# Four reorderings around the attention loop of a decoder layer, and stacked gate weights

### Which function is being tuned?

```python
x = layernorm(x + autocorrelation(x))
# cross-attention: 32 heads; bias has one 128x128 block a head
score = softmax(where(mask, q @ k.T + bias, -inf)); attn = score @ v
x = layernorm(x + hidden + attn @ w_out.T)
# feed-forward
logits = x @ gate_w                       # 512 -> 8
top2 = sum(top_k(logits, 2))
shared = relu(x @ up_w) ** 2 @ down_w     # 512 -> 1024 -> 512
routed = ((x @ fc1_w) @ expert_w * top2) @ fc2_w
x = layernorm(x + layernorm(shared + routed) * gamma + beta)
```

### Which lines change?

At the entrance of attention, GpSimd makes the bias tile of unit 1 before the low values of unit 0, and TensorE projects the queries of unit 3 between the transposes and the attention of unit 0, where it did so after the scores of unit 2. (The projection of unit 4 is written in another place, and stays between the scores of unit 3 and the transposes of unit 2.) At the joint, `outputs` can do one head of a pair; the first head's products of the last two units are put ahead of and between the first transposes. GpSimd waits for the last probabilities before it splits UP[3] and no longer after, and splits FC2 after two powers. VectorE puts `x2(1)` behind the last attended parts. For the logits, high and low gate weights lie side by side, 16 columns; one matmul with both by the high rows replaces two. Sixteen rows of logit parts are then copied, and a matmul with two stacked 8x8 identities turns and adds them.

```diff
             k_lo(1, 1)
+            bias_and_mask(1, 0, 1)
             v_lo(0, 0)
-            bias_and_mask(1, 0, 1)
             v_lo(1, 1)
...
                         split_low(UP[2])
+                        pool.wait_ge(s_probs_ready, units)
                         split_low(UP[3])
-                        pool.wait_ge(s_probs_ready, units)
                         split_low(FC1)
                         split_low(EXPERT)
...
-                        split_low(FC2)
...
-            for tile in range(HB):
-                y_power(tile)
+            y_power(0)
+            y_power(1)
+            split_low(FC2)
+            y_power(2)
+            y_power(3)
...
                         x2(0)
-                        x2(1)
                         attended_rest(n, j)
                         attended(n, j)
+                        x2(1)
...
-            def outputs(o, g, first_tile, which=range(2)):
+            def outputs(o, g, first_tile, which=range(2), heads=range(2)):
...
-                if due(4 * g + 2 + 2 * hf):
-                    pe.wait_ge(s_a_lo, 4 * g + 2 + 2 * hf)
+                if due(4 * g + 2 * hf + heads[-1] + 1):
+                    pe.wait_ge(s_a_lo, 4 * g + 2 * hf + heads[-1] + 1)
...
-                    for hp in range(2):
+                    for hp in heads:
...
-                    if front and not (is_first(g) and j == 0):
+                    if front and not (is_first(g) and j < 3):
                         project(n + 2, *after(g, j, 2), psQ)
...
+                    if is_first(g) and j == 0:
+                        project(3, 0, 3, psQ)
                     attend(n, g, j)
                     if front:
                         scores(n + 2)
+                    if is_first(g) and j == 1:
+                        project(4, *after(g, j, 3), psQ)
...
                 for c in range(DC):
-                    last = mm3(banks[2][0:NE, :], lambda i: gate[i][:, c, :],
-                               lambda i: xn[i][:, c, half_cols(hf)], c == 0, c == DC - 1)
-                last.then_inc(s_lg_mm, 1)
+                    both_parts = gate[:, c].rearrange("p i n -> p (i n)")
+                    if c < DC - 1:
+                        mm(banks[2][0:2 * NE, :], both_parts, xn[0][:, c, half_cols(hf)], start=c == 0, stop=False)
+                    mm(banks[2][0:NE, :], gate[:, c, 0], xn[1][:, c, half_cols(hf)], start=False, stop=False)
+                mm(banks[2][0:2 * NE, :], both_parts, xn[0][:, c, half_cols(hf)], start=False, stop=True
+                   ).then_inc(s_lg_mm, 1)
...
-                    last = nc.tensor.transpose(banks[3][:, b * NE:(b + 1) * NE],
-                                               flat(rest)[0:NE, tile_cols(b)], ident[0:NE, 0:NE])
+                    last = mm(banks[3][:, b * NE:(b + 1) * NE], flat(rest)[0:2 * NE, tile_cols(b)], both[:, :],
+                              start=True, stop=True)
...
+            outputs(units - 2, PAIRS - 1, 4, (0, 1), (0,))
             x2_transposes(0)
+            outputs(units - 1, PAIRS - 1, 6, (0,), (0,))
             x2_transposes(1)
-            outputs(units - 2, PAIRS - 1, 4)
+            outputs(units - 2, PAIRS - 1, 4, (0, 1), (1,))
+            outputs(units - 1, PAIRS - 1, 6, (0,), (1,))
             x2_transposes(2)
-            outputs(units - 1, PAIRS - 1, 6, (0,))
+            outputs(units - 1, PAIRS - 1, 6, (1,))
             x2_transposes(3)
-            outputs(units - 1, PAIRS - 1, 6, (1,))
             fuse()
```

More of the change, by code:

```diff
@@ L99, in build @@
         vd = nc.dram_tensor("v_blocks", (4 * PAIRS, P, HALF), F32, kind="Internal").ap()
-        gate = hilo("gate", [P, DC, NE])
+        gate = sb("gate", [P, DC, 2, NE], F32R)
+        both = sb("both", [2 * NE, NE])
         lg8 = sb("lg8", [P, B, 8])
@@ L474, in ffn_slot, with gate_rows @@
             return 2 + k % 2 if k in UP else k % SLOTS
+        def gate_rows(slot):
+            return raw[:, slot, LC * LAT:GX].rearrange("p (c n) -> p c n", c=DC)
         def ffn_landed(k):
@@ L876, in pair_pool @@
                         pool.wait_ge(s_gate_hi, 1)
-                        nc.gpsimd.tensor_tensor(flat(gate[1]), raw[:, ffn_slot(EXPERT), LC * LAT:GX], flat(gate[0]),
+                        nc.gpsimd.tensor_tensor(gate[:, :, 1], gate_rows(ffn_slot(EXPERT)), gate[:, :, 0],
                                                 ALU.subtract).then_inc(s_gate_lo, 1)
-                        split_low(FC2)
             def split_low(k):
@@ L1237, in ffn_hi @@
                 if k == EXPERT:
-                    copy_hi(flat(gate[0]), raw[:, slot, LC * LAT:GX]).then_inc(s_gate_hi, 1)
+                    copy_hi(gate[:, :, 0], gate_rows(slot)).then_inc(s_gate_hi, 1)
             def attended_hi(n, before, j):
@@ L1332, in logits_copy @@
                     act.wait_ge(s_lg_turned, hf)
-                a.activation(flat(rest)[0:NE, :], banks[2][0:NE, :], ACT.Copy).then_inc(s_lg_copied, 1)
+                a.activation(flat(rest)[0:2 * NE, :], banks[2][0:2 * NE, :], ACT.Copy).then_inc(s_lg_copied, 1)
             def routed_scale(hf, b):
@@ L1645, in _ @@
             t_sums(0)
+            dve.wait_ge(s_consts, 5)
+            v.tensor_tensor(both[:, :], ident[0:2 * NE, 0:NE], ident[0:2 * NE, NE:2 * NE], ALU.add)
             ctx_lo(2)
@@ L2037, in outputs @@
                         pe.wait_ge(s_o_add, 2 * o + (i - 1))
-                    for hp in range(2):
+                    for hp in heads:
                         last = mm3(out_banks(o)[i][:, :], lambda i_: at[i_][:, hf, hp, lt], lambda i_: wo_of(g)[i_][:, hp, :],
                                    hp == 0, hp == 1)
-                    last.then_inc(s_o_mm, 1)
+                    if heads[-1] == 1:
+                        last.then_inc(s_o_mm, 1)
             warm_up()
```

### What does the profiler show before the change?

The page is one execution under the profiler, slowest core; times in us unless marked ns, Lnnn a source line. Parts: engine busy times, 40 slices in busy tenths (PEclk is TensorE's granted clock), DMA queues, the critical chain, the costliest instruction groups (busy, mean ns, idle before and its releaser), DMA issues.

```text
span 1015.4 us, 18524 instructions
## 1 busy us (share of the span) xinstructions
PE 989.4 (97%) x5652; PEld 860.8 (85%) x5652; DVE 714.0 (70%) x1709; ACT 518.0 (51%) x1276; POOL 554.8 (55%) x505
## 2 busy tenths in 40 slices
PE   9999999999999988999999999999999999899996
PEld 8888788799999977888888888888888888678785
DVE  6768676675556647887878787878787878742526
ACT  7745444432222227656566656666666666444160
POOL 0345867454445438766666666765666666741113
PEclk9999999999999998999999999999999999899999
DMA  7543445363444346323332333332333413300011
GB/s 269 177 156 125 156 161 178 129 228 137 170 153 167 122 144 213 94 88 106 115 120 89 100 103 118 106 113 85 107 106 106 129 46 113 107 1 1 1 42 41
DMA packets 57585, 119.81 MB, mean 118 GB/s; under 512 B 7232, under 2 KB 11328, under 8 KB 57536
## 3 DMA queue, kind: packets, MB, share of 16 engines
q1 hardware_dynamic: 57536, 119.19, 35.3%
HBM read 83.51 MB, written 35.65 MB: 117 GB/s over the span
## 4 chain that ended last, share of the span: by engine, by line
PE 74%; DVE 3%; POOL 2%; issue 1%; ACT 0%; POOLq 0%; DVEq 0%; ACTq 0%
PE psum L1842 20%; PE psum L1844 20%; PE psum L1843 20%; PE psum L1848 8%; PE psum L1849 3%; PE psum L2008 3%; POOL stat L915 0%; PE psum L2102 0%; POOL wvq_lo L883 0%; DVE st L1752 0%; DVE smx L1750 0%; DVE pt L1388 0%; POOL mix L883 0%; DVE acc L1769 0%; DVE esum L1493 0%
## 5 line engine op out<-in xcount | busy, mean ns | idle before, releaser
L1842 PE MATMUL psum<-mix,av_hi 128*128 128x256 f32 (+1 forms) x496 | 171.8, 346 | 0.0
L707 POOL TENSOR_TENSOR mix<-kf,mix 128x512 fp32r<-128x512 f32 x64 | 83.1, 1299 | 161.1 <-ACT mix L964 161.1
L1842 PE MATMUL psum<-xn_lo,ext_hi 128*128 128x512 f32 x256 | 104.2, 407 | 0.0
L1178 ACT ACTIVATE smx<-smx,nmin 128x128 f32<-128x128 f32 x256 | 99.2, 393 | 4.8 <-DVE nmin L1486 4.8
L1842 PEld LDWEIGHTS psum<-mix,av_hi 128*128 128x128 f32 x496 | 94.3, 190 | 7.5
L1844 PE MATMUL psum<-xn_hi,ext_hi 128*128 128x512 f32 x256 | 100.6, 393 | 0.0
L1843 PE MATMUL psum<-xn_hi,ext_lo 128*128 128x512 f32 x256 | 100.1, 391 | 0.0
L1844 PE MATMUL psum<-mix,av_hi 128*128 128x512 f32 x240 | 94.3, 393 | 0.0
L1843 PE MATMUL psum<-mix,av_lo 128*128 128x512 f32 x240 | 93.8, 391 | 0.0
L964 ACT ACTIVATE mix<-psum 128x512 fp32r<-128x512 f32 x70 | 41.7, 597 | 91.3 <-PE psum L1844 88.5
L1513 DVE TENSOR_TENSOR acc<-psum,acc 128x512 f32<-128x512 f32 x128 | 87.1, 681 | 0.1
(11 more groups left out here) (273 smaller groups left out, 3177.5 us busy)
## 6 DMA issues: line engine op xcount, KB each, us to landing
kf<-k_blocks SPq DMA_DIRECT2D x64, 256.0 KB, 2.7
wvq_hi<-v_blocks SPq DMA_DIRECT2D x64, 256.0 KB, 2.9
raw<-in_wk SPq DMA_DIRECT2D x16, 512.0 KB, 3.6
k_blocks<-far SPq DMA_DIRECT2D x32, 256.0 KB, 2.2
raw<-in_wv SPq DMA_DIRECT2D x16, 512.0 KB, 3.9
v_blocks<-rows SPq DMA_DIRECT2D x32, 256.0 KB, 2.2
raw<-in_wq SPq DMA_DIRECT2D x16, 512.0 KB, 3.3
raw<-in_wo SPq DMA_DIRECT2D x16, 512.0 KB, 3.3
```

The lines of the kernel that those rows point to most:

```text
L707: g.tensor_tensor(dst_lo, src, dst_hi, ALU.subtract).then_inc(s_lo, 1)
L1178: a.activation(soft[parity][:, b, :], soft[parity][:, b, :], ACT.Exp, bias=nmin[:, b:b + 1], scale=-1.0, accum_out=esum[:, 0, b:b + 1]).th ...
L1842: mm(out, lhs(0), rhs(1), start=first, stop=False)
```

### How fast was the old version?

| | |
|---|---|
| time, median of 3 | 1017.29 us (1016.25 to 1017.5) |
| profiled execution, time / span | 1017.27 / 1015.4 us |
| granted TensorE clock, mean | 0.991 |
| TensorE matmul busy | 989.4 us (97%) |
| VectorE busy | 714.0 us (70%) |
| ScalarE busy | 518.0 us (51%) |
| GpSimd busy | 554.8 us (55%) |
| chain that ended last | PE 74%, DVE 3%, POOL 2%, issue 1% |

### What did the forecast say?

TensorE was taken to bound the kernel almost everywhere. Joint 3.5, gate 1.4 and entrance 0.3 sum to 5.2 us off 1017.3, giving 1012.1 us, 8 times in 10 between 1009.3 and 1014.8.

### Faster or slower?

The kernel needs nearly the same time, 0.25% less.

The changed kernel takes 1014.66 us (median of nine, 1014.23 to 1015.9), the one before beside it 1017.29 us (median of nine); the ratio is 0.9975, 95% interval 0.9966 to 0.9984. So it is faster by 2.6 us; 5.2 us were forecast, and the time lies just inside the range that was given.

The account below looks back on a forecast made before the run.

Parts of the forecast that it names:

- the entrance of attention: First units of attention: early bias tile and moved projection together counted as 0.3 us of gain.
- the joint: Around the first normalised tile: idle time plus slow stretch worth up to 5.9 us, of which 3.5 us was counted.
- The gate: Logits: eight 512-column matmuls go, 1.9 us, less perhaps 0.5 us for real matmuls; 1.4 us of gain counted.
- the early bias tile: First units: VectorE waits 2.45 us for the bias tile and TensorE 4.05 us; making it early takes about 2 us off.
- the moved projection: First units: waits for unit 2's low queries, starts only about 1.4 us earlier; a gap of about 3 us opens.
- the sentence on the other side: Strongest counter-case: entrance gaps halve the clock, costing 2.2 us; stalled x2(1) reopens the joint's gap; about 1018 us.
- the 0.5 us allowed for real matmuls in place of small transposes: Gate: perhaps 0.5 us taken from the 1.9 us saved by removing eight matmuls.
- the lower clock: Joint, before the change: eight transposes take 2.12 us against 1.03; some nine matmuls at half speed, about 1.8 us.
- The forecast stall of `x2(1)`: Joint: the FC2 split may stall x2(1), so 3.5 us was counted of up to 5.9 us.
- Holding back UP[3]: Joint: with the UP[3] split held back, VectorE gains about 2 us.

### Why was the prediction wrong?

The direction was right and the main gain was found, but the kernel became 2.6 us faster and not 5.2. The largest miss is the entrance of attention: 0.3 us of gain were counted, and it cost 0.8 us (with the entrance alone put back the kernel took 1013.87 us, and 1014.66 us as changed). The gate brought 0.8 us less than counted, and the joint 0.5 us less.

**The entrance: the step that failed.** The forecast took about 2 us off for the early bias tile and netted that with the moved projection to 0.3 us, which puts the projection's cost at about 1.7 us. It costs 3.9 us: with the early bias tile and the projections in their old place the kernel took 1010.74 us, against 1014.66 us. The bias tile brought more than counted, 3.1 us (1013.87 to 1010.74 us). The two waits that spoil the projection were named rightly: it waits for low queries that VectorE makes behind the probabilities' low part (3.04 us idle), and in its old place a gap of 3.09 us opens. The terms were too small. TensorE resumed 0.9 us earlier than before (380.55 against 381.44 us), where 1.4 us were counted, and the gap of about 3 us replaced one of 1.47 us, so that idle time grew by 0.6 us. And the clock stood in no term of the sum, only in the sentence on the other side ("both gaps at the entrance halve the clock, costing 2.2 us there").

What the clock does there: the kernel before pays for a stretch at the lower level at the entrance too (granted clock 0.50 from 381 to 386 us, behind its gap of 4.05 us), about 2.2 us; the changed one pays about 3.1 us behind the second of its gaps (0.52 from 391 to 396 us). So the change added only about 0.9 us of it in these two executions. But all of it can be avoided: with both gaps filled by transposes of the identity, and the attention of unit 1 starting no earlier, the clock stayed at 1.00 there and the kernel took 1012.13 us, 2.5 us less.

**What else the projection cost.** With the wait for unit 2's low queries taken from it, the kernel took 1012.40 us: that wait is 2.3 us of the 3.9, and the place is the other 1.7. In its old place the projection had covered the time in which VectorE works through what stands ahead of unit 1's low probabilities (385.37 to 388.14 us in the changed kernel).

**The gate: mis-sized, 0.6 us for 1.4.** Eight 512-column matmuls did go, 0.23 us each. The step that failed is the 0.5 us allowed for real matmuls in place of small transposes. From the matmul ahead of the turning to the one behind it took 0.66 us with transposes (907.14 to 907.80) and 1.30 us with matmuls (904.46 to 905.76), in each half: 1.28 us given back of 1.8. With the gate as before the kernel took 1015.23 us, 0.57 more. Each of the full fp32 matmuls stands as two records in the trace and costs 0.25 us from start to start; the Trainium skill says that true FP32 takes four passes through the array (FP8 and Floating Point Precision, TensorE Precision Notes). No run here shows four passes.

**The joint: about right, 3.0 to 3.5 us for 3.5.** With the joint undone the kernel took 1017.67 us, 3.0 us more than the changed one; in the two profiled executions the stretch from the last probabilities' transposes to the first up product became 3.5 us shorter. Nearly all of that is the clock. The idle time hardly fell: one gap of 2.98 us before, two of 1.70 and 1.09 us after. But behind neither of the two did the clock fall (mean granted clock from 850 to 890 us 1.00, against 0.91 before). Before, the eight transposes and twelve matmuls behind the gap took 7.07 us (874.79 to 881.86); by their distances at full clock they would take about 3.6 us, and 0.26 us of the rest is a wait. So the lower clock cost about 3.2 us by this estimate, where the forecast had 2.9. The forecast stall of `x2(1)` came (1.80 us instead of 0.55), and it is the 1.70 us gap.

The shares within the joint were not as argued. Holding back UP[3] is worth about 0.3 us, no more than these medians scatter (1015.00 us without it), although it freed VectorE of a stall of about 2.1 us. GpSimd's order without TensorE's and VectorE's brings nothing: 1017.88 us, with gaps of 1.41 and 2.36 us and the lower clock behind the second. So the gain depends on the output matmuls ahead of the transposes and the second tile's later place, taken together; which of the two it is, and whether the FC2 split's new place adds to it, was not tried.

A check of the parts: joint 3.0 and gate 0.6 less entrance 0.8 is 2.8 us, and 2.6 were measured.

### What carries over to other kernels?

When work is moved into a gap of the bottleneck engine, look at what it waits for and at what it covered in its old place: here it could start only when the gap was nearly over, and opened a second one. Count a gap of TensorE of two to four microseconds with the slow stretch that may follow, 2 to 3 us more here, and look in the rows of the clock whether the kernel before pays for it already: then it is a gain to be had and no new cost. Splitting a gap in two shorter ones was enough at the joint (1.70 and 1.09 us) and not at the entrance (3.04 and 3.09 us). Where a gap can't be closed, dummy work with no consumer is a cheap cure: 22 transposes in the last gap, beside the other edits, gave 1007.62 us. When matmuls are saved by stacking operands, price what unstacks them by the distance between the neighbours' starts; four transposes of sixteen rows took TensorE 0.35 us, with the addition left to VectorE, and four fp32 matmuls that turn and add 0.98 us.

### What did the runs show that was not expected?

- How long TensorE runs at the lower clock behind a gap differs between executions of one program. Two kernels with the same program at the entrance were profiled; from 381 to 386 us the granted clock was 0.70 in one and 0.50 in the other, and the entrance took 16.08 and 17.63 us. The length of the gap alone doesn't decide it either: in the changed kernel's profile the 3.04 us gap was followed by full clock and the 3.09 us one by half, and in two others the clock fell behind gaps of 2.35 and 1.71 us only after about 1 and 0.6 us of work. With the early bias alone three executions took 1010.35 to 1010.94 us at a mean granted clock of 0.995 to 0.997, and one 1012.49 us at 0.993. The Trainium skill calls the number of slow matmuls variable from run to run (TensorE: Matmul & The Clock Gate, What's actually happening), and the runs agree. A median of four or five executions can shift by this.
- A four-column VectorE instruction of 0.17 us took 2.27 us beside a GpSimd split, and one of 0.55 us took 1.80 and 2.56 us, each until 0.02 to 0.28 us after the split's end. With GpSimd waiting for the tile first it took 0.54 us.
